# GpSimd forms two units from B in one instruction of 128x2048 in place of two of 128x1024

**Profile.** How to read it: one execution, slowest core, us unless ns; L and a number is a source line. 1 busy time by engine, 2 the same in 40 slices (tenths; PEclk the granted TensorE clock), 3 DMA queues, 4 the chain that set the end, 5 groups by cost and what they waited for, 6 DMA issues and landing times.

```text
span 2630.5 us, 19717 instructions
## 1 busy us (share of the span) xinstructions
PE 2324.0 (88%) x5404; PEld 989.5 (38%) x5404; DVE 2102.1 (80%) x2547; ACT 1295.0 (49%) x2306; POOL 1999.6 (76%) x869
## 2 busy tenths in 40 slices
PE   7996999999997899999998899999995788888789
PEld 4542433343343333343333333333332333333334
DVE  4432888988896999999998789888998999999801
ACT  4641555555554555555555355545554544544300
POOL 0001888898887989999998888888888999999800
PEclk9997999999998999999999899999997899999989
DMA  4434232222235533333338323323325311211233
GB/s 148 151 141 157 92 101 96 94 75 94 87 101 182 212 117 117 110 107 109 117 111 294 109 96 109 115 94 109 104 88 206 103 54 63 73 59 60 80 132 116
DMA packets 137581, 301.32 MB, mean 115 GB/s; under 512 B 22208, under 2 KB 38848, under 8 KB 133376
## 3 DMA queue, kind: packets, MB, share of 16 engines
q1 hardware_dynamic: 137472, 300.07, 33.6%
HBM read 228.18 MB, written 71.70 MB: 114 GB/s over the span
## 4 chain that ended last, share of the span: by engine, by line
DVE 29%; PE 28%; POOL 21%; ACT 9%; issue 9%; DMA 2%; SPq 0%; DVEq 0%; ACTq 0%; POOLq 0%
POOL hb L1233 12%; DVE da L1081 11%; POOL hb L1221 9%; PE ps L520 8%; DVE ps L1110 7%; PE ps L603 6%; PE ps L621 6%; ACT da L844 5%; DVE hb L1081 5%; PE ps L588 4%; DVE hb L1098 3%; PE da L520 2%; DVE xc L1050 2%; ACT L856 1%; PE ps L487 1%
## 5 line engine op out<-in xcount | busy, mean ns | idle before, releaser
L1221 POOL TENSOR_TENSOR hb<-dtu,bb 128x1024 f32<-128x1024 f32 x512 | 1198.9, 2357 | 48.8 <-DVE dtu L1066 48.8
L844 ACT ACTIVATE da<-ndt,aex 128x512 f32<-128x512 f32 x1024 | 682.9, 686 | 959.4 <-DVE hb L1098 612.8
L1233 POOL TENSOR_TENSOR hb<-hb,cb 128x1024 f32<-128x1024 f32 x352 | 828.8, 2355 | 263.8 <-ACT states L851 201.7
L603 PE MATMUL ps<-hb,idt 128*128 128x512 f32 x1024 | 509.4, 632 | 147.1 <-POOL hb L1233 128.4
L1081 DVE TENSOR_TENSOR_SCAN hb<-da,hb 128x512 f32<-128x512 f32 x384 | 454.0, 1210 | 138.6 <-ACT da L844 75.0
L621 PE MATMUL ps<-yb,wo 128*128 128x512 f32 x1024 | 482.1, 626 | 74.9 <-DVE xo L1132 49.6
L1110 DVE TENSOR_TENSOR ps<-ps,hb 128x512 f32<-128x512 f32 x512 | 348.3, 680 | 76.0 <-PE ps L603 50.4
L1081 DVE TENSOR_TENSOR_SCAN hb<-da,states,hb 128x512 f32<-128x512 f32 x320 | 392.3, 1267 | 17.6 <-ACT da L844 16.0
L520 PE MATMUL ps<-xn,wx 128*128 128x512 f32 x768 | 349.9, 609 | 15.8 <-issue 15.8
L603 PEld LDWEIGHTS ps<-hb,idt 128*128 128x128 f32 x1024 | 193.4, 197 | 432.8 <-issue 206.2
L520 PE MATMUL ps<-xn,wg 128*128 128x512 f32 x768 | 345.0, 599 | 0.9 <-ACT fo L779 0.9
(11 more groups left out here) (125 smaller groups left out, 1730.3 us busy)
## 6 DMA issues: line engine op xcount, KB each, us to landing
wx<-w_in SPq DMA_DIRECT2D x64, 512.0 KB, 3.7
wo<-w_o SPq DMA_DIRECT2D x64, 512.0 KB, 3.4
wg<-w_g SPq DMA_DIRECT2D x48, 512.0 KB, 3.7
u_d<-uo SPq DMA_DIRECT2D x64, 256.0 KB, 2.0
ui<-u_d SPq DMA_DIRECT2D x64, 256.0 KB, 3.2
bb<-bc_d SPq DMA_DIRECT2D x16, 1024.0 KB, 8.9
cb<-bc_d SPq DMA_DIRECT2D x16, 1024.0 KB, 6.9
sgi<-sg_d SPq DMA_DIRECT2D x64, 256.0 KB, 2.8
```

The costliest lines, as they stand in the source:

```text
L603: ins = mm(p_y, idt[:], hb[:, q, n, :], start=(q == 0 and n == 0), stop=(q == PE_U[c] - 1 and n == U - 1))
L844: f(da[:, n, :], ndt[:, gs % 2, :], ACT.Exp, scale=aex[:, gs % 2, k:k + 1]).then_inc(act_da, 1)
L1221: nc.gpsimd.tensor_tensor(hb[:, q], w, bb[:, q * U:(q + 1) * U, :], ALU.mult).then_inc(pool_b, 1)
L1233: nc.gpsimd.tensor_tensor(hb[:, q], hb[:, q], cb[:, q * U:(q + 1) * U, :], ALU.mult).then_inc(pool_c, 1)
```

**Timings so far.**

- median of three runs: 2631.84 us
- the profiled execution: 2632.68 us, span 2630.5 us
- TensorE, matmul: busy 2324.0 us (88%)
- VectorE: busy 2102.1 us (80%)
- GpSimd: busy 1999.6 us (76%)
- ScalarE: busy 1295.0 us (49%)
- granted TensorE clock, mean: 0.948

**Task.**

```python
dt = jax.nn.softplus(ts @ W_dt.T + b_dt)
A = -jnp.exp(A_log)
def step(state, inp):
    dt_t, B_t, C_t, u_t = inp
    dA = jnp.exp(dt_t[..., None] * A)
    state = state * dA + (dt_t * u_t)[..., None] * B_t[:, None, :]
    y = jnp.einsum('bdn,bn->bd', state, C_t)
    return (state, y)
_, ys = jax.lax.scan(step, init, (dt, Bm, Cm, x))
y = (ys + x * D) * silu(gate)
s = y @ W_out.T
# the other branch, with a small expert mixture in ffn
return x + s * silu(ffn(xn))
```

**Change tried.**

`times_b` is given an even `q` only, and issues one instruction for units `q` and `q + 1` (two dimensions of `hb` are merged, `dtu` is broadcast over four states). The waits for both units come before it. The semaphore `pool_b` counts pairs in place of units. The calls of `times_b` with an odd `q` are gone; the calls of `times_c` stay as they were.

```diff
@@ -404,7 +404,7 @@
                     c = (gs + 1) // MT
                     sp.wait_ge(st_bc, 16 * (c + 1))
                     for n in range(PB):
-                        sp.wait_ge(pool_b, NU * gs + UPB * (n + 1))
+                        sp.wait_ge(pool_b, NU // 2 * gs + n + 1)
                         load_b(c, n)
                         last = UPB * (n + 1) - 1
                         if last < POOL_U[c - 1]:
@@ -1062,14 +1062,14 @@
                 dve.wait_ge(act_nd, gs + 1)
                 dve.wait_ge(ld_u[gs % 2], 16 * (gs // 2 + 1))
                 if gs > 1:
-                    dve.wait_ge(pool_b, NU * (gs - 1))
+                    dve.wait_ge(pool_b, NU // 2 * (gs - 1))
                 v.scalar_tensor_tensor(dtu[:, gs % 2, :], p_z, -1.0, ui[:, gs % 2, :], ALU.mult, ALU.mult).then_inc(dve_dt, 1)
 
             def scan(gs, q, n):
                 c, m, k = gs // MT, gs % MT, q * U + n
                 dve.wait_ge(act_da, n_scan(gs, k))
                 if n == 0:
-                    dve.wait_ge(pool_b, NU * gs + q + 1)
+                    dve.wait_ge(pool_b, NU // 2 * gs + q // 2 + 1)
                 init = 0.0
                 if c % HALVES > 0:
                     init = states[:, m, k:k + 1]
@@ -1217,8 +1217,11 @@
                         pool.wait_ge(pe_y, n_sum(gs - 1, q))
                     else:
                         pool.wait_ge(dve_a, n_add(gs - 1, q, U - 1))
-                w = dtu[:, gs % 2, :].rearrange("p (a t) -> p a t", a=1).broadcast_to([P, U, T])
-                nc.gpsimd.tensor_tensor(hb[:, q], w, bb[:, q * U:(q + 1) * U, :], ALU.mult).then_inc(pool_b, 1)
+                if q % 2 == 0:
+                    times_b(gs, q + 1)
+                    w = dtu[:, gs % 2, :].rearrange("p (a t) -> p a t", a=1).broadcast_to([P, 2 * U, T])
+                    nc.gpsimd.tensor_tensor(hb[:, q:q + 2].rearrange("p a b t -> p (a b) t"), w,
+                                            bb[:, q * U:(q + 2) * U, :], ALU.mult).then_inc(pool_b, 1)
 
             def times_c(gs, q):
                 c = gs // MT
@@ -1233,15 +1236,14 @@
                 nc.gpsimd.tensor_tensor(hb[:, q], hb[:, q], cb[:, q * U:(q + 1) * U, :], ALU.mult).then_inc(pool_c, 1)
 
             times_b(0, 0)
-            times_b(0, 1)
             for gs in range(XT):
                 times_b(gs, 2)
                 for q in range(1, NU):
                     times_c(gs, q - 1)
-                    if q + 2 < NU:
+                    if q in (2, 4):
                         times_b(gs, q + 2)
-                    else:
-                        times_b(gs + 1, q + 2 - NU)
+                    elif q == 6:
+                        times_b(gs + 1, 0)
 
 
 _OUTS = ("out", (NC, OT, P, T))
```

**Estimate beforehand.** GpSimd, VectorE and TensorE were taken as close to full, so GpSimd's serving order matters. About 17 us in the last chunk, 0 to 19 us in the first three and 2.3 us for the first scan led to 2654 us, range 2622 to 2690.

**Outcome.** New time over old: 1.0145, so slower.

After the change the kernel takes 2665.95 us (median of 4 runs, 2663.46 to 2667.97) against 2629.8 us for the kernel before in the same series, 36 us slower. The ratio on record is 1.0145, with a 95% interval of 1.0117 to 1.0174; it stands for 38 us, 2 us more than the medians differ by. The profiled execution after has a span of 2661.6 us against 2630.5.

What follows compares the result with a forecast made beforehand.

Steps and rivals of the forecast that it cites:

- the pause: On GpSimd between c0 and c1, where b3 no longer stands: a wait of about 1.4 us a tile in the last chunk.
- a loop of 3.7 us to c1, 16.2 us of instructions up to b67 and 10.2 us from unit 6 to the next c0: Last chunk, from one c0 to the next: 30.1 us less 0.2 us saved, 1.1 us more a tile, about 17 us.
- GpSimd's idle time there: First three chunks, before multiplications by C: about 4 us a tile, absorbing b3 moved ahead of c0 and the wait before c1.
- c2 and c4 end 2.3 us later: First three chunks, behind a double unit: waiting sums lose 0 to 0.4 us a tile, 0 to 19 us.
- 0.1 us a start: On GpSimd: estimated cost of starting one instruction, with four starts a tile and 256 in all removed.
- The way to the other side: GpSimd-bound stretches: starts at 0.3 us save 1.2 us a tile, giving 2602 us; faster by over 1% had chance 0.12.
- The 2.3 us for a later first scan: At the kernel's first scan: it waits for two units from B, adding 2.3 us.

**Why the prediction was right, and where a size was off.**

Here b4 is GpSimd's work from B on unit 4, b45 the one instruction for units 4 and 5, and c4 GpSimd's multiplication of unit 4 by C.

**The main cause.** The change makes the kernel 36 us slower because of the order that pairs force on GpSimd. No b3 stands between c0 and c1 any more, so GpSimd pauses before c1 (1.4 us a tile in the last chunk, 2.1 us in chunk 1); and b7 has moved ahead of what others wait for: the scan of unit 6 in the last chunk, as units are handed over in pairs, and c4 in chunk 1. Both together lengthen the tile by the pause, less the starts that merging saves (0.3 us) and the slack there was (0.4 us in chunk 1): about 1.1 us in the last chunk, where 1.15 were measured, and 1.4 us in every second tile of chunk 1, where 1.5 were. Shown by runs:

- With the pair split into two instructions in the same places the kernel takes 2680.5 us, so merging itself saves 15 us.
- With a signal after each unit in place of each pair besides, it takes 2642.6 us. That gives back 38 us, all of it in the last chunk, where the scan of unit 6 no longer waits for b7.
- With c4 moved from behind b7 to between b6 and b7 besides, it takes 2612.0 us, and chunk 1 gives back 19.8 us. (GpSimd's waits for a pair's two units came singly in this run too; in chunk 1 the kernel without that had waited 0.0 us at them.)
- With double instructions and pair signals kept and only b45 moved ahead of c1, which removes the pause, it takes 2638.3 us: the last chunk gives back 29.9 us and chunk 1 12.2 us. Chunk 2 took 12.7 us more in that run, which was not separated.

**The last chunk: mechanism right, size partly.** The prediction named both parts, the pause and b7. It had a loop of 3.7 us to c1, 16.2 us of instructions up to b67 and 10.2 us from unit 6 to the next c0, 29.9 us in place of 28.8. The trace has 30.0 us in 11 of the 16. It gave 17 us for the chunk; 25.7 us were measured in the two traces, and with the last chunk left as before, the kernel's loss fell by about 21 us. Most of what was missing are 6.3 us in five tiles of 31.27 us: the granted clock averages 0.72 in a stretch of 12 us that takes in the last sum, the sum takes 3.78 us in place of 1.98, and VectorE waits 1.17 us for it. Why the low clock meets the sum in these tiles is open.

**The first three chunks: total in the bounds, wrong step.** The prediction said that GpSimd's idle time there, about 4 us a tile, takes up the pause before c1, and that c2 and c4 end 2.3 us later behind a double unit and cost the sums that wait for them 0 to 0.4 us a tile, 0 to 19 us in all. With pairs in these chunks alone the loss was 16.5 us. But it isn't spread: in the traces chunk 0 lost 1.3 us and chunk 1 lost 15.3 us, most of it as 1.5 us in every second tile. There VectorE's add of unit 4 had 0.4 us of slack, and c4 came 1.8 us later. The step that was wrong is the pause: it is not taken up. As much work stands between c0 and c4 as before, and the 1.8 us are the pause of 2.12 us less two starts. With b45 ahead of c1 the pause is gone, c4 ends 20.6 us after c0 although it still stands behind b67, and chunk 1 takes 570.7 us in place of 582.9. With c4 ahead of b7 and the pause still there it ends 20.4 us after c0, and the chunk takes 565.6 us. c2 was not moved in that run, so it shows no cost in chunk 1. That the loss came out within the bounds is therefore partly luck: one chunk lost nearly all of it, by more a tile than the 0.4 us allowed.

**The starts: mis-sized.** The estimate was 0.1 us a start. Double instructions follow each other at 4.47 us and single ones at 2.31 us, so a start costs 2 x 2.31 - 4.47 = 0.15 us, and the run with the pair split lost 15 us, not the 38 us of 256 starts: only those on a tile's loop count. The way to the other side, 0.3 us a start, is out. The 2.3 us for a later first scan are nothing: the first scan starts 6.1 us after GpSimd's first instruction in both traces, so it doesn't wait for the second unit, which is done after 4.5 us.

**The total.** 2654 us were predicted, 2665.95 measured, inside the range. The prediction's own terms (17 us, 2.3 us and 0 to 19 us on top of 2632) give 2651 to 2670 us; 2654 leaves 3 us for the first three chunks, for which it gives no reason. That term, 16.5 us measured, is the larger part of the 12 us, and the slow tiles of the last chunk (6.3 us) are the other; the first scan, at nothing, takes 2.3 us back. Slower by over 1% came and had a chance of 0.42; within 1%, which had 0.46, did not. The loop of chunk 1 was not followed to its end as that of the last chunk was: it would have shown the pause on the way to c4, and that c4 had 0.4 us of slack.

**What to carry to other kernels.**

Two instructions of an in-order engine made one do two things besides the saved start: the consumer of the first half waits for the second, and whatever stood between the halves moves. Price each handover in both directions along the loop of one tile: the saving is 0.15 us a piece here, a handover that comes a whole instruction late costs up to 2.3 us. Look for the pause that the moved instruction used to fill, too: putting another instruction there took about 1% off with all pairs kept (2638.3 us). Then try the order with single instructions: the best kernel here (2612.0 us, 13 us under the kernel before in its series) keeps them, with two units from B and two by C in turn and the multiplication of unit 4 brought forward.

**What the runs showed of the hardware.**

On GpSimd 1024 more elements a partition take 4.47 - 2.31 = 2.16 us, 2.1 ns each, and what an instruction costs besides is 0.15 us from start to start. The Trainium skill, "GPSIMD Engine Reference", section 3.1, gives 4497 ns for an add of 2048 elements in float32; the multiplication of this size takes 4526 ns here, so the trace agrees.

TensorE's granted clock fell for a few microseconds in every second tile of the last chunk, before the change and after it (a mean of 0.72 of 2.4 GHz over 12 us, so partly 1.2 GHz). Before, the fall lay behind the last sums of a tile, and the tiles kept their 28.8 us. After, in five of the 16 tiles, the last four matmuls of 128x512 fell into it, took 3.78 us in place of 1.98, and the tile took 1.27 us more. TensorE had been idle for 2.8 us ahead of the sum before these, but so it had in three tiles in which the last four kept 1.98 us. What decides which tiles is open.
